# Two passes over the second layer's feed-forward become one stream of eight token tiles

**Profiler page.** One profiled execution on the slowest core, in us unless ns is written; L12 is line 12 of the kernel. 1 busy time (PEld: TensorE's weight loads), 2 busy tenths in 40 slices (PEclk: granted clock), 3 DMA queues, 4 the chain that ended last, 5 costly groups with the idle time before them and its releaser, 6 DMA issues. The chain is left out here.

```text
span 857.9 us, 13857 instructions
## 1 busy us (share of the span) xinstructions
PE 715.5 (83%) x4399; PEld 473.9 (55%) x4399; DVE 546.8 (64%) x1655; ACT 348.9 (41%) x617; POOL 206.9 (24%) x299
## 2 busy tenths in 40 slices
PE   9999987878877745968786998976888889998995
PEld 4543556656764632646665776743233226776774
DVE  6787888886755965577675453445876856513554
ACT  2653555555437611512013413425468784212220
POOL 0003782001000220011413451542233220251331
PEclk9999999998888966879998799998589999999998
DMA  6993420400000400000133050012000033032314
GB/s 201 337 204 96 140 87 8 140 11 2 3 1 1 148 1 0 1 1 1 54 116 118 32 185 26 22 53 70 1 2 3 1 124 82 26 111 61 104 66 166
DMA packets 55487, 60.17 MB, mean 70 GB/s; under 512 B 13832, under 2 KB 48729, under 8 KB 55417
## 3 DMA queue, kind: packets, MB, share of 16 engines
q1 hardware_dynamic: 50328, 45.96, 18.8%
q0 software_dynamic: 4848, 13.28, 4.4%
q10 hardware_dynamic: 240, 0.05, 0.0%
HBM read 34.86 MB, written 24.20 MB: 69 GB/s over the span
## 5 line engine op out<-in xcount | busy, mean ns | idle before, releaser
L1856 ACT ACTIVATE arenas<-psum 128x512 f32<-128x512 f32 (+5 forms) x81 | 55.4, 703 | 59.7 <-PE psum L1095 40.5
L3053 DVE TENSOR_REDUCE arenas<-psum 128x2 f32<-128x512 f32 x96 | 62.1, 685 | 19.6 <-PE psum L1652 18.3
L1095 PE MATMUL psum<-conb,shared 128*128 128x128 bf16 (+2 forms) x512 | 41.7, 240 | 19.4 <-POOL shared L909 9.2
L907 POOL TENSOR_SCALAR arenas<-arenas,small 128x1024 f32<-128x1024 f32 x8 | 9.0, 1121 | 202.4 <-DVE small L2798 202.4
L1095 PEld LDWEIGHTS psum<-conb,shared 128*128 128x128 bf16 (+2 forms) x512 | 36.5, 126 | 27.6 <-issue 16.1
L921 POOL DMA_INDIRECT experts_l<-shared,small x30 | 29.2, 975 | 82.4 <-ACT shared L2148 70.5
L1543 PE MATMUL psum<-arenas,early 128*128 128x256 f32 (+1 forms) x192 | 43.9, 383 | 1.3 <-issue 1.0
L1856 ACT ACTIVATE late<-psum 128x512 f32<-128x512 f32 (+1 forms) x51 | 24.5, 504 | 48.2 <-PE psum L1095 48.1
L1095 PE MATMUL psum<-con,early 128*128 128x128 f32 (+1 forms) x188 | 32.5, 294 | 11.7 <-DVE early L2296 4.0
L2192 ACT ACTIVATE early<-psum 128x1024 f32<-128x1024 f32 x32 | 32.4, 1036 | 23.5 <-PE psum L1669 23.2
L3018 DVE TENSOR_TENSOR shared<-shared,psum 128x128 f32<-128x128 f32 x30 | 8.5, 286 | 51.3 <-PE psum L1605 29.2
(11 more groups left out here) (435 smaller groups left out, 1819.2 us busy)
## 6 DMA issues: line engine op xcount, KB each, us to landing
sorted_l<-late SPq DMA_DIRECT2D x3, 1920.0 KB, 17.8
early<-sorted_l SPq DMA_DIRECT2D x6, 645.0 KB, 5.8
early<-in_L_ffn_sw SPq DMA_DIRECT2D x3, 1024.0 KB, 9.0
late<-sorted_l SPq DMA_DIRECT2D x23, 129.0 KB, 2.0
sorted_l<-late SPq DMA_DIRECT2D x1, 2944.0 KB, 24.0
early<-in_L_ffn_We_gate_up SPq DMA_DIRECT2D x2, 1408.0 KB
early<-in_L_ffn_expert_w SPq DMA_DIRECT2D x2, 1024.0 KB, 6.9
early<-in_L_ffn_w SPq DMA_DIRECT2D x1, 2048.0 KB, 8.3
```

The costliest lines, as they stand in the source:

```text
L907: pool.tensor_scalar(ha[s][:, rows], ha[s][:, rows], c2[s][:, t:t + 1], ROUND, ALU.mult, ALU.add)
L1095: last = pe.transpose(v[0:parts, at:at + k], src, idn[0:k, 0:k])
L1856: act.activation(dst, view(v), ACT.Copy, scale=scale).then_inc(f.drained(i, key), 1)
L3053: dve.tensor_reduce(nm, q3d(f.slot(0, ("max", w, k)), 2, S), X, ALU.max, negate=True)\
```

**Starting point.**

| | before |
|---|---|
| median time of 3 runs | 852.88 us (851.64 to 859.55) |
| the profiled execution's own time | 859.66 us |
| its span in the trace | 857.9 us |
| TensorE (PE) matmul busy | 715.5 us, 83% |
| VectorE (DVE) busy | 546.8 us, 64% |
| ScalarE (ACT) busy | 348.9 us, 41% |
| GpSimd (POOL) busy | 206.9 us, 24% |
| mean granted clock of TensorE | 0.908 of full speed |

**Computes.**

```python
def act_quant(x):                       # per token, 8 bits
    scale = 128.0 / clip(max(abs(x), axis=-1), 1e-5)
    return clip(round(x * scale), -128, 127) / scale
def weight_quant(w):                    # ternary
    scale = 1.0 / clip(mean(abs(w)), 1e-5)
    return clip(round(w * scale), -1, 1) / scale
def bitlinear(x, w):
    return einsum('bsh,oh->bso', act_quant(x), weight_quant(w))

# the layer numbered two here (L1 in the reference's names); x is (4, 256, 256)
x = x + tanh(g_xattn[1]) * L1_xattn(layernorm(x), ctx)
y = layernorm(x)
inner = silu(bitlinear(y, w_gate)) * bitlinear(y, w_up)          # (4, 256, 1024)
x = x + tanh(g_ffn[1]) * bitlinear(fwht(inner), w_down)          # fwht: Walsh-Hadamard over 1024
# the layer after it (L2): an adjacency mix per batch, then shared and routed feed-forward
A = (1 - gamma) * layernorm(x) + gamma * top_k_adjacency(ctx)
x = x + tanh(g_xattn[2]) * A
y = layernorm(x)
x = x + tanh(g_ffn[2]) * ((silu(y @ sw1.T) * (y @ sw2.T)) @ sw3.T + routed_two_of_eight(y))
```

**Change tried.** The two calls of `ffn1` become one generator over eight tiles and eleven steps, on all engines. It is divided after 50 of its steps, which is behind the down product of the first pair's second batch. The first part is woven with `prep2`, the rest with the third layer's feed-forward of the first pair. The turned input rows of the second pair are made inside the stream, and so are their norm and quantisation on VectorE (`second_rows`), one piece at each gate product, and the mixing of the next layer's input (`mixing`). The evacuation of the turned quantised rows, which VectorE did with a clamp at 127, becomes a copy on ScalarE, and the clamp moves to GpSimd's quantising instruction. The points at which GpSimd sends the routed rows move from the second pair's tiles two and three to its tiles three and four. The places where side steps are put (`beside_f1`, `beside_f2`) change with it. The diff is cut; ScalarE's program changes as TensorE's does.

```diff
+        TILES1 = 4 * T
+
+        AHEAD_F1 = {2 * T - 1: (1, 0), 3 * T - 1: (1, 1)}
+
+        def tile1(r):
+
+            return r // (2 * T), r // T % 2, r % T
+
...
+            moved = []
+            for step in range(TILES1 + 3):
+                if 0 <= step - 3:
+                    if step in AHEAD_F1:
+                        moved += [("qT", *AHEAD_F1[step])]
+                    moved += [("yT", *tile1(step - 3))]
+                    if step % T == 0:
+                        moved += [("dn", *tile1(step - 3)[0:2])]
+            assert T == 2
+            return dict(A=([3], 1, [("qT", 0, 0), ("qT", 0, 1)] + moved),
+                        B=([4, 5], 1, [(w, *tile1(r), h) for r in range(TILES1) for h in range(2) for w in "gu"]),
+                        C=([6, 7], 1, [(name, *tile1(r), h) for step in range(TILES1 + 1)
+                                       for name, r in (("hT", step), ("had", step - 1)) if 0 <= r < TILES1 for h in range(2)]))
 
...
-        beside_f1 = paced(8, (25, 1))
+
+        THERE_F1 = 50
+        beside_f1 = paced(4, (25, 1.4))
 
         TILES_THERE = 9
-        beside_f2 = paced(0, (2, 0), (2, 1), (30, 0.95)) + paced(31, (5, 2))
+        beside_f2 = paced(0, (22, 1.25)) + paced(31, (3, 2))
...
-        SEND_AT = {(1, 0, 1): range(0, 2), (1, 1, 0): range(2, 4)}
+        SEND_AT = {(1, 1, 0): range(0, 2), (1, 1, 1): range(2, 4)}
...
-                        pool.tensor_scalar(yqb[s][:, rows], ha[s][:, rows], -ROUND, 1.0, ALU.add, ALU.mult)\
+                        pool.tensor_scalar(yqb[s][:, rows], ha[s][:, rows], -ROUND, QB - 1, ALU.add, ALU.min)\
                             .then_inc(yq_ready.sem, 1)
...
-            def ffn1(i):
+            def ffn1():
...
+                for step in range(TILES1 + 3):
+                    if step < TILES1:
+                        i, s, t = tile1(step)
+                        pe.wait_ge(fa.drained(0, ("qT", i, s)), fa.read(0, ("qT", i, s)))
                         for h in range(2):
...
+                    if step in AHEAD_F1:
+                        quantised_turned(*AHEAD_F1[step])
+                        yield
+                    if 0 <= step - 3 < TILES1:
+                        i, s, t = tile1(step - 3)
                         pe.wait_ge(yq_ready.sem, yq_ready.count(2 * i + s, t + 1))
-                        turn(fa, i, ("yT", s, t), [(P, c * P, yqb[s][:, t * H_FFN + c * P:t * H_FFN + (c + 1) * P])
-                                                   for c in range(HC)], identb, BF16)
+                        turn(fa, 0, ("yT", i, s, t), [(P, c * P, yqb[s][:, t * H_FFN + c * P:t * H_FFN + (c + 1) * P])
+                                                      for c in range(HC)], identb, BF16)
                         yield
                         if t == T - 1:
-                            pe.wait_ge(fa.drained(i, ("dn", s)), fa.empty(i, ("dn", s)))
...
-                if i > 0:
-                    yield from steps(MIX)
+                yield from steps(MIX)
...
-            weave(ffn1(0), prep2(), beside_f1)
+            stream = ffn1()
+            weave(islice(stream, THERE_F1), prep2(), beside_f1)
...
-            weave(chain(ffn2(0), downs2(0), last_adjacency(), islice(tiles, TILES_THERE)), ffn1(1), beside_f2)
+            weave(chain(ffn2(0), downs2(0), last_adjacency(), islice(tiles, TILES_THERE)), stream, beside_f2)
...
+                    if 0 <= step - 3 < TILES1:
+                        i, s, t = tile1(step - 3)
+                        move(fa, 0, ("yT", i, s, t), yqT[s][:, t * H_FFN:(t + 1) * H_FFN], lambda v: v.bitcast(BF16))
+                        yield from steps(1 + t)
+                yield from steps(MIX)
...
+                yield
+
+            def second_rows():
+
+                fa = pl["l1f"]["A"]
+                rows = x_rows(range(2, 4))
+                statistics(rows)
+                yield
+                yield from root_steps(EPS)
+                for s in range(2):
+                    dve.wait_ge(fa.filled, fa.full(0, ("qT", 0, s)))
+                write_normalised("l1f", rows, xn)
+                dve.drain()
+                yield
+                yield from quantise(1)
...
+                alone(quantise(0))
+                second = second_rows()
                 yield from steps(2)
-                for step in range(2 * T + 3):
-                    if step < 2 * T:
-                        s, t = step // T, step % T
+                for step in range(TILES1 + 3):
+
+                    if step in (2 * T + 1, 4 * T + 1):
+                        mixed = mixing(2 * (step // (2 * T)) - 2)
+                    if step < TILES1:
+                        i, s, t = tile1(step)
                         for h in range(2):
-                            dve.wait_ge(fb.filled, fb.full(i, ("u", s, t, h)))
-                            at, v = t * H_FFN + h * BANK, fb.slot(i, ("u", s, t, h))
-                            dve.wait_ge(fb.drained(i, ("g", s, t, h)), fb.read(i, ("g", s, t, h)))
+                            if step >= 2 * T:
+                                dve.wait_ge(fa.filled, fa.full(0, ("yT", *tile1(step - 2 * T))))
+                            dve.wait_ge(fb.filled, fb.full(0, ("u", i, s, t, h)))
...
+                    if 0 <= step - 1 < TILES1:
+                        if step == 2 * T + 1:
+                            next(mixed)
...
+                    if 0 <= step - 2 < TILES1:
+                        for _ in transform(*tile1(step - 2)):
+                            if step >= 2 * T + 1:
+                                next(mixed, None)
+                            yield
+                    if step in AHEAD_F1:
+                        yield
+                    if 0 <= step - 3 < TILES1:
+                        i, s, t = tile1(step - 3)
                         yield
                         if t == T - 1:
-                            dve.wait_ge(fa.filled, fa.full(i, ("dn", s)))
-                            n, v = 2 * i + s, fa.slot(i, ("dn", s))
+                            if s == 1:
+                                alone(mixed)
+                            dve.wait_ge(fa.filled, fa.full(0, ("dn", i, s)))
+                            n, v = 2 * i + s, fa.slot(0, ("dn", i, s))
                             for t in range(T):
                                 xt = xs[:, n, t * D:(t + 1) * D]
                                 added = dve.scalar_tensor_tensor(xt, v[:, t * D:(t + 1) * D], e3[s][:, t:t + 1], xt,
                                                                  ALU.mult, ALU.add)
-                            added.then_inc(fa.drained(i, ("dn", s)), 1)
+                            added.then_inc(fa.drained(0, ("dn", i, s)), 1)
                             yield
-                    if step == 2 * T + 1:
-                        mixed(2 * i)
...
+                yield from mix(1)
...
+            def mixing(n):
+
+                dve.drain()
+                rows = x_rows(range(n, n + 1))
+                statistics(rows)
+                yield
+                yield from root_steps(EPS)
                 for k, row in enumerate(rows):
                     normalised(k, bfly[:, k * D:(k + 1) * D], row)
                 dve.drain()
                 dve.scalar_tensor_tensor(xs[:, n, :], bfly[:, 0:W], keep_x, xs[:, n, :], ALU.mult, ALU.add)
                 dve.drain()
+                yield
                 dve.scalar_tensor_tensor(xs[:, n, :], adj[:, n, :], keep_a, xs[:, n, :], ALU.mult, ALU.add)
                 dve.drain()
+                yield
```

More of the change, by code:

```diff
@@ L564, in flamingo_gated @@
         plan("l2f", 0, **ffn2_keys([0, 1], 2, [("AT", 0), ("AT", 1)]))
-        plan("l1f", 1, **ffn1_keys())
         UNITS = 2 * B
@@ L1470, in prep2, with quantised_turned @@
                 yield
-            def ffn1(i):
+            def ffn1():
                 fa, fb, fc = (pl["l1f"][g] for g in "ABC")
-                banks_free("l1f", i)
+                banks_free("l1f", 0)
+                def quantised_turned(i, s):
+                    pe.wait_ge(xq_ready.sem, xq_ready.count(2 * i + s))
+                    turn(fa, 0, ("qT", i, s), [(P, c * S + t * P, xq[s][:, t * D + c * P:t * D + (c + 1) * P])
+                                               for c in range(DC) for t in range(T)], identb, BF16)
                 for s in range(2):
-                    pe.wait_ge(xq_ready.sem, xq_ready.count(2 * i + s))
-                    turn_x(fa, i, s, ("qT", s), xq[s], identb, BF16)
+                    quantised_turned(0, s)
                     yield
-                for step in range(2 * T + 3):
-                    if step < 2 * T:
-                        s, t = step // T, step % T
-                        pe.wait_ge(fa.drained(i, ("qT", s)), fa.read(i, ("qT", s)))
+                for step in range(TILES1 + 3):
+                    if step < TILES1:
+                        i, s, t = tile1(step)
+                        pe.wait_ge(fa.drained(0, ("qT", i, s)), fa.read(0, ("qT", i, s)))
```

(125 more changed lines are left out.)

38 lines of the change are left out of this document (12 added, 26 removed).

**Outcome.** Run time went down by 1.4%.

| | before | after |
|---|---|---|
| median time | 854.12 us (851.64 to 859.55, 4 runs) | 841.99 us (841.59 to 842.84, 4 runs) |
| ratio | 1 | 0.986, 95% interval 0.9828 to 0.9891 |
| span of the profiled execution | 857.9 us | 839.7 us |
| TensorE matmul busy | 715.5 us | 705.0 us |
| VectorE busy | 546.8 us | 543.6 us |

The account below looks back on a forecast made before the run. The prediction took TensorE as 83% busy except in the drain and ramp between the second layer's two feed-forward passes. It summed 17 + 6 - 11 to a 12 us gain on 854.12 us, expecting 841 us, within 829 to 855 us.

Parts of the forecast that it names:

- The hole: 300 to 340 us, where the second layer's feed-forward passes meet: TensorE busy 9.38 and 10.54 of each 20 us, drain and ramp.
- The failed step: Evacuation copies moved to ScalarE were said to help VectorE little where it is last; no term in the sum.
- The sum, 17 + 6 - 11 = 12 us: Second layer's two passes: work leaving the later stretch plus ramp waits saved, less first part's growth; gain of 12 us.
- The 17 us: Second pair's 24 gate and up products, two turns and one Hadamard move into the drain, leaving the stretch behind 340 us.
- the 6 us: Waits of the second pass's ramp expected to go, an estimate of 6 us.
- the 11 us: First part's growth: VectorE, nearly full from 280 to 300 us, gets six more products, 4.5 us, and a transform with norm.
- TensorE's own work: Work moved into the drain: 24 products of 0.466 us, 11.2 us, and three pieces of 2.1 us each.
- The rival: VectorE's order chains the longer stream, routed rows arrive late; up to 4 us lost, near 857 us; no separate chance.

**Why the prediction was right in the time and wrong in its reason.**

The main cause: the copy of the turned quantised rows, 0.69 us for each tile, left VectorE's fixed order. There it stood behind the transform of the next tile and the mixing beside it, some 8 us of work once the two pairs overlap, while TensorE waited for it. Without this move the overlap of the two pairs is worth nothing; with it the overlap pays as well. Five kernels show it. "Both parts" is the time from the first gate product of the second layer to the second pair's first shared product of the third; busy, not busy and granted clock are TensorE's in it, each from one trace.

| | ratio to before | both parts | busy | not busy | clock |
|---|---|---|---|---|---|
| two passes, copies by VectorE (before) | 1 | 219.6 us | 161.5 us | 58.0 us | 0.83 |
| two passes, copies by ScalarE | 0.9913 (0.9882 to 0.9944) | 217.3 us | 164.2 us | 53.1 us | 0.81 |
| one stream, copies by VectorE | 1.0022 (0.9985 to 1.0059) | 220.8 us | 156.7 us | 64.0 us | 0.85 |
| one stream, copies by ScalarE (after, 841.99 us) | 0.986 (0.9828 to 0.9891) | 209.1 us | 155.4 us | 53.8 us | 0.88 |
| the same, seven of the eight copies held until VectorE is through with the next tile's transform | 1.0035 (1.0004 to 1.0066) | 223.9 us | 159.1 us | 64.8 us | 0.85 |

The overlap shortens TensorE's busy time, by 4.8 and 8.8 us, at a higher granted clock; by itself it adds 6.0 us of waits and so loses this again. Moving the copies takes away waits, 4.9 us without the overlap and 10.3 us with it. (Some ten matmul records are missing in the second and third trace, about 2 us that may count as busy or not.) In the stream eight copies of 0.69 us, 5.5 us of work, are worth 1.6 points, some 14 us. With GpSimd's instruction the cheap one in both, so that only the copies differ, it is 1.9 points, 0.9831 (0.9792 to 0.987) against 1.0022. How the gain of the whole change divides is not settled: by the ratios the copies alone give 0.9 points and the overlap on top of them 0.5, with intervals that just overlap; by the traces they give 2.3 and 8.2 us.

- **The hole.** The prediction saw TensorE half idle from 300 to 340 us and read it as the drain of one pipeline and the ramp of the next, in which each engine waits for the only tile that is left. That was the right place, and for the longest wait in it, 7.06 us for GpSimd's quantising, the reading holds in so far as the kernel after has no wait for GpSimd in the first part; one of 6.5 us stands in the second. But the prediction quoted the 4.17 us ahead of the first pair's last down product, and there the tile was ready: TensorE had turned it by 321.64 us, and VectorE copied it at 325.06 us, when it was through with the norm and the mixing of the next layer's input.
- **The failed step: "the copies that go to ScalarE help VectorE little where it is last".** They were priced by their length and left out of the sum. What they cost was their place: with ScalarE making the copies but held until VectorE's transform was through, nothing of the gain is left, although VectorE had none of them. With VectorE making them but the first four earlier in its order, the kernel took 0.9945 (0.9913 to 0.9978). This also shows that place is not all: VectorE's load, or the place of the other four, keeps it 0.85 points above the full change. How these two divide isn't settled.
- **The sum, 17 + 6 - 11 = 12 us.** The 17 us were TensorE's work that leaves the second part, the 6 us waits of the second pass's ramp, the 11 us what the first part grows by. The second part lost 63 matmuls and 14.3 us of TensorE's busy time, not 17 (the prediction's own terms add up to 17.5); its time not busy went from 29.2 to 29.8 us, so the 6 us were no gain; and the first part grew by 3.2 us, not by 11. That makes 10.5 us, and the medians say 12.1 us. That the forecast of 12 us came so near is luck: two terms were too high and the one against them too high as well. The 11 us are what the stream with VectorE's copies shows, 81.98 to 93.02 us, and there they eat the whole gain.
- **TensorE's own work.** The prediction moved it at its old price. The 863 or 864 matmuls of the two parts took 155.4 us instead of 161.5 us, as the granted clock was 0.86 and 0.89 instead of 0.77 and 0.86. That is 6.2 of the 10.5 us between the two traces.
- **The rival, "the first part grows by as much as the second shrinks".** That is what the stream with VectorE's copies does: the first part 11.0 us longer, the second 9.9 us shorter. Its second half, that the routed rows come late, did not happen: TensorE's wait ahead of the first routed tiles is 2.00 us in the kernel after and 1.99 us in the kernel before, both for the adjacency that VectorE adds.
- **Weaving VectorE's norms and mixing into the stream** played no part that can be measured: done in one piece each, the kernel took 0.9869 (0.981 to 0.9928).
- **Not tested by themselves** are the new places of the side steps and of the sending of the routed rows. The stream with VectorE's copies has them too and gains nothing, so they don't bring the gain alone; whether they help beside the moved copies stays open.

What the Trainium skill, PSUM — Partial Sum Buffer, section "Engine vs sequencer instructions", says fits this: the queues of ScalarE, VectorE and GpSimd are strictly first in, first out. The trace of the stream with VectorE's copies agrees: a copy of 0.68 us whose input was there at about 334 us began at 342.44 us, behind the transform.

**What to carry to other kernels.**

Before two pipelines are merged, follow one tile around the engines, and look at each short evacuation: how long was its input ready before its engine came to it? Here 0.7 us of work cost up to 9 us of TensorE's time, because it stood behind a long step of another tile; on an engine with time to spare (ScalarE was busy 41% of the span) the same copy makes the overlap pay, although it takes 1.03 us there instead of 0.69 us. Price a small instruction by its place in the engine's order, not only by its length, and look at what the releaser named beside a wait was doing just before.

**What the runs showed of the hardware.**

GpSimd's 128x1024 instruction from f32 to bf16 took three and a half times as long when its second operation was a minimum with 127 instead of a multiplication by 1.0. The line's instructions (minimum, median and maximum ns), first of the kernel after, with add and minimum:

```profile
L927 POOL TENSOR_SCALAR shared<-arenas x8: 3624/3626/3773, 286.3 to 417.6; 128x1024 bf16<-128x1024 f32 x8
```

and of the same stream with add and multiplication, the clamp left out:

```profile
L927 POOL TENSOR_SCALAR shared<-arenas x8: 1043/1043/1044, 283.9 to 414.5; 128x1024 bf16<-128x1024 f32 x8
```

The kernel before had 1046 ns, and 3627 ns with the minimum put in. The Trainium skill, GPSIMD Engine Reference, section "Engine selection", has one-input elementwise work run at roughly line rate on GpSimd; the multiplication's 1.04 us for 1024 elements a partition agrees with that, at about 1 ns each (VectorE's reduction of as many took 1.22 us), and the minimum's 3.63 us does not. It comes to 8 times 2.58 us, 20.6 us, and GpSimd's busy time rose by 19.6 us. In this kernel most of it is hidden: with the clamp left out both parts were 1.8 us shorter.

TensorE's down block of sixteen products took 1.92 us where TensorE had waited 1.12 us (the kernel after) or 3.43 us (the stream with VectorE's first four copies made earlier), both at a granted clock of 1.00, the 2.4 GHz level. It took 3.59 us where it had waited 4.17 us (the kernel before) and 3.60 us where it had waited 9.38 us (the stream with ScalarE's copies held), both at 0.50, the 1.2 GHz level, and 3.25 us at 0.58 where it had waited 9.04 us (the stream with VectorE's copies). In these traces the long waits are paid a second time, in the products behind them.
